# Last stretch of an attention and expert kernel: VectorE sums the next image's result rows one image ahead

**Trace summary.** The page is one execution under the profiler, slowest core; times in us unless marked ns, Lnnn a source line. Parts: engine busy times, 40 slices in busy tenths (PEclk is TensorE's granted clock), DMA queues, the critical chain, the costliest instruction groups (busy, mean ns, idle before and its releaser), DMA issues.

```text
span 938.0 us, 16820 instructions
## 1 busy us (share of the span) xinstructions
PE 720.5 (77%) x4193; PEld 661.2 (70%) x4193; DVE 658.4 (70%) x2132; ACT 534.7 (57%) x1195; POOL 557.4 (59%) x552
## 2 busy tenths in 40 slices
PE   5776757777677520299999999999999999993443
PEld 4665546555566410299999999999999999992332
DVE  3688888888878741177777787777777777772554
ACT  3556456565455410177777777777777777771000
POOL 1037777777777777356766666667666667674000
PEclk9889998999988765599999999999999999997555
DMA  5153635335333223222324252244325322524992
GB/s 193 39 179 101 210 120 167 120 123 183 105 120 119 95 75 124 64 65 80 121 84 160 76 162 85 84 153 123 129 80 198 86 80 77 172 66 172 416 401 113
DMA packets 53335, 124.78 MB, mean 133 GB/s; under 512 B 13081, under 2 KB 29250, under 8 KB 51234
## 3 DMA queue, kind: packets, MB, share of 16 engines
q1 hardware_dynamic: 29858, 77.09, 25.3%
q0 software_dynamic: 17088, 35.55, 11.0%
q10 hardware_dynamic: 6336, 11.54, 3.4%
HBM read 65.35 MB, written 58.79 MB: 132 GB/s over the span
## 4 chain that ended last, share of the span: by engine, by line
PE 56%; POOL 18%; DVE 10%; issue 10%; DMA 2%; ACT 2%; SPq 1%; POOLq 1%; DVEq 0%; ACTq 0%
POOL rows L1146 17%; PE pR L402 7%; PE pM L407 7%; PE pM L408 7%; PE pM L409 7%; PE pT L407 3%; PE pT L409 3%; PE pT L408 3%; PE pX L407 3%; PE pX L409 3%; PE pX L408 3%; PE pT L402 3%; DVE f_tm L1124 2%; PE pX L402 2%; DVE stats L781 2%
## 5 line engine op out<-in xcount | busy, mean ns | idle before, releaser
L1166 POOL DMA_INDIRECT outs<-y_tm,orow x276 | 305.8, 1108 | 164.2 <-DVE y_tm L1076 99.7
L1146 POOL DMA_INDIRECT rows<-f_tm,slot x256 | 247.7, 968 | 134.1 <-issue 78.7
L1048 DVE TENSOR_TENSOR hl<-t_cm,hh 128x768 fp32r<-128x768 f32 x184 | 176.8, 961 | 50.6 <-ACT hh L723 47.0
L407 PE MATMUL pM<-hh,weights 128*128 128x384 f32 x368 | 127.8, 347 | 0.0
L408 PE MATMUL pM<-hl,weights 128*128 128x384 f32 x368 | 123.9, 337 | 0.0
L409 PE MATMUL pM<-hh,weights 128*128 128x384 f32 x368 | 123.8, 336 | 0.0
L713 ACT ACTIVATE t_cm<-pT,cols 128x384 f32<-128x384 f32 x184 | 97.1, 579 | 38.3 <-PE pT L409 38.3
L713 ACT ACTIVATE t_cm<-pX,cols 128x384 f32<-128x384 f32 x184 | 97.1, 573 | 0.0
L723 ACT ACTIVATE hh<-t_cm 128x768 fp32r<-128x768 f32 x92 | 77.9, 847 | 30.2 <-PE pM L409 24.8
L1036 DVE TENSOR_TENSOR xl<-pR,xh 128x384 fp32r<-128x384 f32 x92 | 51.3, 557 | 50.6 <-ACT xh L704 49.6
L402 PE MATMUL pR<-ident,xg 128*128 128x128 f32 x276 | 47.0, 280 | 40.7 <-DMA xg<-rows 39.3
(11 more groups left out here) (186 smaller groups left out, 1637.2 us busy)
## 6 DMA issues: line engine op xcount, KB each, us to landing
xg<-rows SPq DMA_DIRECT2D x92, 198.0 KB
images<-in_x SPq DMA_DIRECT2D x32, 512.0 KB, 4.1
images<-outs SPq DMA_DIRECT2D x10, 1024.0 KB, 12.1
x2d<-images SPq DMA_DIRECT2D x16, 512.0 KB, 4.9
images<-x2d SPq DMA_DIRECT2D x16, 512.0 KB
out<-images ACTq DMA_DIRECT2D x16, 512.0 KB, 7.6
rows<-z SPq DMA_DIRECT2D x16, 396.0 KB, 3.4
z<-outs SPq DMA_DIRECT2D x6, 1024.0 KB, 10.1
```

What stands on the lines that cost most here:

```text
L407: pe.matmul(dst, ah, bh, start=start, stop=False)
L1048: ve.tensor_tensor(hl[half][:, :], h[half][:, 0:HALF * TILE], hh[half][:, :].bitcast(F32), ALU.subtract)\
L1146: po.indirect_dma_start(rows[:, :], bass.IndirectOffsetOnAxis(ap=slot[par][:, k, s:s + 1], axis=0), f_tm[par][:, s, :], None).then_inc(row ...
L1166: po.indirect_dma_start(outs[:, :], bass.IndirectOffsetOnAxis(ap=orow[j][:, s:s + 1], axis=0), y_tm[j][:, s, :], None).then_inc(outs_sent[ ...
```

**Starting point.**

- median of 3 executions: 940.37 us (939.94 to 942.62)
- profiled execution: 939.76 us, its span 938.0 us
- mean granted TensorE clock: 0.883
- first z_add starts: 863.13 us
- last result starts: 933.68 us

**Reference program.**

```python
x = x + _L0_conv_ref(_ln_c(x), ...)
t = _to_tokens(x)
...
for e in range(E):
    h = jax.nn.gelu(xf @ W1[e] + b1[e], approximate=False)
    out = out + w_dense[:, e:e + 1] * (h @ W2[e] + b2[e])
...
t = t + _L0_ffn_ref(_ln_t(t), ...)
x = _from_tokens(t, x)
```

**Change tried.** Before the loop VectorE sums the rows of image 0. In the loop it sums those of image n + 1 ahead of the addition of image n. Waits, buffers and instructions are the same, in another order.

```diff
             ve.sem_inc(S["z_added"], 2)
             ve.sem_inc(S["result_ready"], 2)
             ve.wait_ge(x2_back, 16 * IMAGES)
-            phase3(ve, z_add, result)
+            z_add(0, 0)
+            for n in range(IMAGES):
+                if n + 1 < IMAGES:
+                    z_add(n + 1, (n + 1) % 2)
+                result(n, n % 2)
```

**Forecast.** Transfers at 420 GB/s were taken to bound the last stretch: from 860 us, 55.6 us to the last load's landing at 915.7 us, then 3.34 and 4.32 us, a span near 923.4 us; predicted 925.8 us, range 922.5 to 930.0.

**Effect.** Run time went down by 1.7%.

| | before | after |
|---|---|---|
| median | 940.15 us (939.66 to 942.62, 4 runs) | 924.27 us (922.99 to 925.90, 4 runs) |
| profiled execution, its span | 939.76 us, 938.0 us | 924.15 us, 922.4 us |
| transfers of the last stretch, first issue to the span's end | 79.9 us | 65.0 us |

The ratio is 0.9827, with a 95% interval of 0.9804 to 0.9850: 1.7% faster, 15.9 us between the medians. Between the two profiled spans it is 15.6 us, and 14.9 us of that lie in the last stretch, as the third line of the table shows. The other 0.7 us is the start of that stretch, which came at 857.37 us after and 858.11 us before; nothing in front of it was changed, so it isn't put down to the change.

A forecast was written before the change was run, and what follows sets the result against it.

The forecast's parts named there:

- The ring: Last stretch before the change: sum, eight turns and final addition follow one another without overlap, 4.48 us an image; the change opens it.
- The new limit: Last stretch after the change: transfers at 420 GB/s set 3.74 us an image, over VectorE's 2.4 us.
- VectorE's two operations: Sum and addition in the last stretch: about 1.22 us each, some 2.4 us an image after the change.
- The last load: End of the last stretch: it lands at 915.7 us, after 23.3 MB in 55.6 us, with 12 to 13 stores done.
- The tail: Behind the last load: sum and turns 3.34 us, then last addition and store 4.32 us; span ends near 923.4 us.
- from span to measured time: Whole kernel: step from the forecast span's end near 923.4 us to the forecast time of 925.8 us, 2.37 us added.
- The way to no gain: Last stretch: colliding loads and stores fall below 351 GB/s, old pace stays, about 941 us; within 0.3% was given 0.03.
- no saturated row: Profile windows before the change: none with transfers at their full share shows a rate as low as 351 GB/s.

**Why the prediction was right.**

It gave 925.8 us in a range of 922.5 to 930.0 us, and the changed kernel took 924.27 us. The main cause of the gain is this: the order on VectorE made one image a ring of sum, eight turns (transposes on TensorE) and addition, 4.48 us long, in which neither engine overlapped the other; with the next sum taken ahead, the ring opened, and the pace fell until the transfers stopped it, at 3.7 us an image. With the load bytes of ten of the 16 images halved, the kernel before stayed where it was (938.99 us beside 938.94 us), while the changed kernel fell to 911.91 us.

- **The ring.** The prediction said that before the change the engines' chain set the pace and not the transfers, though these were at a share of 1.00. It held: the halved loads left 4.48 us an image as it was. After the change VectorE's wait for turns went from 34.0 us to 1.0 us.
- **The new limit.** It said that transfers at 420 GB/s would set 3.74 us an image, for a load of 1.05 MB and a store of 0.52 MB. Measured were 3.68 to 3.71 us between the sums from 881.47 us on, each of them released by a load; the distance just ahead of these was 4.13 us. The pace fell to 3.09 us with the same ten loads cut to three quarters (the kernel then took 919.47 us), and 16 more VectorE operations, 19 us of work, left 924.55 us. Anyone who had only taken VectorE's two operations as the new limit, 2.49 us an image where nothing holds them up, would have forecast a gain about twice as large: 16 x (4.48 - 2.49) = 31.8 us.
- **The last load.** The transfers were taken to run at 420 GB/s from 860 us on, so that the last load would land at 915.7 us, with 12 to 13 stores done (860 + 55.6 is 915.6, a slip of 0.1 us). The last sum starts on it at 914.71 us. Up to 914.69 us the queue of the stores had moved this (packets, MB, share of the 16 engines in that window):

```profile
q10 hardware_dynamic: 1794, 6.57, 27.4%
```

6.57 MB at 0.524 MB a store is 12.5 stores. Of the 1.0 us by which the load landed sooner, 0.74 us is the earlier issue of the first load, at 857.37 us in place of 858.11 us.
- **The tail.** From the last sum 3.34 us to the last addition and 4.32 us to the end were forecast from the kernel before. They came out at 3.35 us (914.71 to 918.06) and 4.34 us (to 922.4 us). No later image is left to overlap with this part, so the change doesn't shorten it.
- **What was a little off.** VectorE's two operations were put at 2.4 us an image; with halved loads they took 2.49 us, as 1.35 us passes from the start of an addition to the start of the next sum (887.06 to 888.41), though only 1.14 us from a sum to the addition. It lies under the transfers and moved nothing. And 2.37 us were added from span to measured time (940.37 - 938.0). This sets the median of several executions beside the span of a single one; that one took 1.76 us more than its span (939.76 - 938.0), and the changed kernel's 1.75 us more (924.15 - 922.4). This 0.62 us and the earlier start of the stretch (0.74 us) make up 1.4 of the 1.65 us between the forecast and the profiled execution of 924.15 us. A nearness of 1.5 us to the median is in part luck, as the kernel before had medians of 938.94, 940.06 and 940.15 us in three measurements.
- **The way to no gain.** The strongest way to no gain that it named was this: loads and stores that lie closer together collide and fall below 351 GB/s, 1.57 MB in 4.48 us, and the old pace stays. They didn't: after the change ten of the eleven windows of 5 us from 860 to 915 us show 419 to 428 GB/s, and one 382 GB/s. The prediction's remark that no saturated row shows a rate as low as 351 GB/s holds for windows of 5 us, the lowest of which was 391 GB/s before the change (870 to 875 us). But the transfers do fall that low for a moment: in the slice of 2.45 us from 869.4 us they moved 351 GB/s before the change, at a share of 0.9 or more; and in the run with three buffers for result rows a whole window of 5 us, 870 to 875 us, had 336 GB/s at a share of 1.00. Such a low rate didn't last in any run. HBM Reference, section "Specifications (TRN2)", in the Trainium skill says that a core which streams alone measures about 425 GB/s, well above the share of about 358 GB/s that each has with both cores at work. This trace agrees with the first figure, at 419 to 428 GB/s with loads and stores together; every run here is of one core, so none shows the second. By the share of 358 GB/s, an estimate from that page, an image would have taken 4.39 us, and nearly all of the gain would have been gone.

**What to carry to other kernels.**

- A resource that is 100% busy isn't the limit while it only works ahead. Before the change transfers were full from 860 to 910 us, with a share of 0.69 and then 0.26 in the two windows behind it, and halving ten loads gained nothing; the test is what ends the last wait in each turn of the loop, and whether fewer bytes would change it.
- When a ring of engines is opened, the gain ends at the next limit, here bytes over rate: 1.57 MB at 420 GB/s. Find it ahead of time from total bytes, and add the tail behind the last load (7.7 us here), which this reordering doesn't shorten.
- A long time from issue to landing (20.3 us here) with the transfers full says only how much was queued. With three buffers for result rows in place of six it fell to 9.8 us, and the kernel took 926.73 us, nearly the 924.27 us with six.

**What the runs showed of the hardware.**

Loads and stores shared one total rate in this stretch after the change: 421 GB/s while only loads ran (860 to 865 us), 419 to 428 GB/s with both, but for one window. That one, 870 to 875 us, had 382 GB/s at a share of 0.99. Each of the seven runs, before and after the change, has such a window within 10 us of its first stores, at 336 to 395 GB/s and a share of 0.98 or more; the cause isn't shown.

TensorE's granted clock was 0.50 (1.2 GHz) from 855 us, the start of a window in which TensorE did nothing, and rose for a moment after the change. The window of 870 to 875 us:

```profile
870.00:875.00 5.00, 2.10 (x14) 1.66 (x13) 3.97 (x5) 0.00 (x0) 0.00 (x0) 0.84 0.99 382
```

The eight turns that began at 871.76 us took 1.07 us in place of 1.94 us:

```profile
871.76 1.07 PE L402 MATMUL pX<-ident,f_tm 128*128 128x128 f32 x8 [0.72 <-DVE f_tm L1124]
```

This gained nothing, since VectorE next waited for a load, until 873.65 us. What raised the clock isn't settled. At the slow pace before the change every window of the stretch stayed at 0.50. But in the run with three buffers they did too, though TensorE was as busy around that place: 3.76 and 3.92 us of the windows 865 to 870 and 870 to 875 us, beside 3.53 us of 865 to 870 us in the changed kernel.
